# A gated mixer with feed-forward layer on 8 cores: the transposes between the two stages, six of eight moved from the DMA queue to TensorE

### What does this kernel compute?

```python
def reference(x, Wq, Wv, Wg, Wo, beta, ln_g, ln_b, w_gate_up, w_down):
    # x: (4, 2048, 2048) float32, 16 heads of 128, 8192 inner columns
    q, v = x @ Wq, x @ Wv
    s = scan(lambda prev, vt: sigmoid(beta) * prev + vt, v)   # along the sequence
    y = layernorm(q * s) * ln_g + ln_b
    a = (y * silu(x @ Wg)) @ Wo
    x = layernorm(x + a)                                      # second norm
    gate, up = split(x @ w_gate_up.T)                         # 2048 -> 2 * 8192
    f = (silu(gate) * up) @ w_down.T                          # 8192 -> 2048
    return layernorm(x + f)
```

### Which lines change?

The branch that turned chunks 0 to 5 by DMA is taken out of `emit_ln2C`, so that the loop below it, which served chunks 6 and 7, serves all eight. The first gate matmul no longer waits for the transposing DMAs, of which there are none left.

```diff
@@ emit_ln2C
             mil[("l2nm", ci)] = tick(inst, "V")
 
-        if ci < NCH - 2 and KT >= 8:
-            @blk.scalar
-            def _(sc, ci=ci):
-                if ci == 0:
-                    sc.wait_ge(sT, mil[("gpdone", NPAN - 1)])
-                sc.wait_ge(sV, mil[("l2nm", ci)])
-                for dt in range(KT):
-                    mil[("l2tx", ci)] = dtick(sc.dma_start(
-                        tbuf[:, dt * TOK + ci * 128: dt * TOK + (ci + 1) * 128],
-                        bbuf[:, ci * D + dt * 128: ci * D + (dt + 1) * 128],
-                        transpose=True), "xt2")
-            return
 
         for g2 in range(ntg):
             idx0 = len(l2t_hist)
@@ emit_pair
                         dwait(t, mil[("gu_g", j)])
                         if j == 0:
                             t.wait_ge(sV, mil["x2T_done"])
-                            dwait(t, mil["x2T_dma"])
                     wtb(t, gbk)
```

### Where does the old version spend its time?

How to read it: one execution, slowest core, us unless ns; L and a number is a source line. 1 busy time by engine, 2 the same in 40 slices (tenths; PEclk the granted TensorE clock), 3 DMA queues, 4 the chain that set the end, 5 groups by cost and what they waited for, 6 DMA issues and landing times.

```text
span 2355.8 us, 25038 instructions; the slowest of 8 cores (2344.2 to 2355.8 us)
## 1 busy us (share of the span) xinstructions
PE 1904.3 (81%) x9655; PEld 960.8 (41%) x9802; DVE 564.9 (24%) x1255; ACT 343.1 (15%) x402; POOL 110.5 (5%) x230
## 2 busy tenths in 40 slices
PE   4898999721966104999999999999999999998860
PEld 2347864300744101444444444444444444443320
DVE  4222234678124300010111111111111111111154
ACT  0100025300001000222211211121121122110002
POOL 1000000000000000000000000000000000000000
PEclk9999999955977656999999999999999999999885
DMA  7652333500052211344633543343354344413113
GB/s 120 113 90 37 64 63 72 89 36 0 1 108 72 50 26 32 72 73 84 113 72 57 103 74 72 72 90 72 54 97 82 68 76 82 79 36 72 36 36 143
DMA packets 47811, 164.17 MB, mean 70 GB/s; under 512 B 19028, under 2 KB 19028, under 8 KB 37460
## 3 DMA queue, kind: packets, MB, share of 16 engines
q0 software_dynamic: 29744, 142.62, 33.6%
q1 hardware_dynamic: 2596, 16.79, 1.9%
q10 hardware_dynamic: 15360, 3.16, 0.7%
HBM read 293.62 MB, written 8.39 MB: 128 GB/s over the span
## 4 chain that ended last, share of the span: by engine, by line
PE 76%; DVE 8%; ACTq 5%; DMA 5%; issue 4%; ACT 2%; DVEq 0%; POOL 0%; POOLq 0%; SPq 0%
PE p L1092 19%; PE p L1123 19%; PE p L1186 18%; ACTq L902 5%; PE p L492 5%; PE p L981 5%; PE p L590 5%; PE p L370 4%; DMA warena<-wd_t 2%; DMA bbuf<-x_loc 2%; DVE sqscr L788 1%; DVE sqscr L790 1%; DVE qbuf L797 1%; DMA warena<-wo 1%; DVE mscr L1026 1%
## 5 line engine op out<-in xcount | busy, mean ns | idle before, releaser
L1092 PE MATMUL p<-tbuf,warena 128*128 128x512 bf16 x2006 | 462.6, 381 | 118.9 <-DMA tbuf<-bbuf 116.8
L1123 PE MATMUL p<-tbuf,warena 128*128 128x512 bf16 x2006 | 460.2, 379 | 2.2
L1092 PEld LDWEIGHTS p<-tbuf,warena 128*128 128x128 bf16 x2048 | 200.9, 98 | 360.1 <-issue 120.2
L1110 ACT ACT_TABLE_LOAD x128 | 164.2, 1283 | 1103.5 <-PE p L1092 1103.5
L1123 PEld LDWEIGHTS p<-tbuf,warena 128*128 128x128 bf16 x2048 | 200.4, 98 | 241.6
L1186 PE MATMUL p<-warena,vbuf 128*128 128x512 bf16 x1005 | 232.8, 391 | 38.6 <-DMA warena<-wd_t 29.6
L981 PE MATMUL p<-warena,qbuf 128*128 128x256 bf16 x1024 | 154.0, 301 | 135.1 <-DVE bbuf L995 79.6
L1186 PE MATMUL p<-warena,qbuf 128*128 128x512 bf16 x1004 | 221.1, 379 | 1.1
L981 PEld LDWEIGHTS p<-warena,qbuf 128*128 128x128 bf16 x1024 | 108.3, 106 | 182.2 <-issue 145.6
L1202 DVE TENSOR_TENSOR bbuf<-bbuf,p 128x512 bf16<-128x512 bf16 x128 | 88.0, 688 | 376.5 <-PE p L1186 376.5
L1186 PEld LDWEIGHTS p<-warena,vbuf 128*128 128x128 bf16 x1024 | 101.6, 100 | 169.1 <-issue 56.2
(11 more groups left out here) (125 smaller groups left out, 695.0 us busy)
## 6 DMA issues: line engine op xcount, KB each, us to landing
warena<-wgu_t POOLq DMA_DIRECT2D x128, 512.0 KB, 6.7
warena<-wd_t POOLq DMA_DIRECT2D x32, 1024.0 KB, 12.2
warena<-wq POOLq DMA_DIRECT2D x8, 1024.0 KB, 9.2
warena<-wv POOLq DMA_DIRECT2D x8, 1024.0 KB, 9.0
warena<-wg POOLq DMA_DIRECT2D x8, 1024.0 KB, 8.2
warena<-wo POOLq DMA_DIRECT2D x8, 1024.0 KB, 18.6
sscr<-x_loc SPq DMA_DIRECT2D x8, 1024.0 KB, 4.8
out_loc<-sscr SPq DMA_DIRECT2D x8, 1024.0 KB, 4.1
```

The lines of the kernel that those rows point to most:

```text
L1092: inst = t.matmul(p[gbk][:, 0:NT], warena[:, (j % 2) * GUSL + k * OPW + ot * 128: (j % 2) * GUSL + k * OPW + (ot + 1) * 128], tbuf[:, k * ...
L1110: inst = sc.activation(sscr[:, SIL_OFF + (gg % 2) * NT: SIL_OFF + (gg % 2 + 1) * NT], p[gbk][:, 0:NT], AF.Silu)
L1123: inst = t.matmul(p[ubk][:, 0:NT], warena[:, (2 + j % 2) * GUSL + k * OPW + ot * 128: (2 + j % 2) * GUSL + k * OPW + (ot + 1) * 128], tbuf ...
```

### How fast was the old version?

| what | value |
|---|---|
| time, median of 3 runs | 2366.57 us |
| time, lowest and highest of the 3 | 2364.66 and 2437.85 us |
| time of the profiled execution | 2357.51 us |
| its span, slowest core | 2355.8 us |
| its spans over all cores | 2344.2 to 2355.8 us |
| granted TensorE clock, mean of each core | 0.902 to 0.911 |
| TensorE busy with matmuls | 1904.3 us (81%) |
| VectorE busy | 564.9 us (24%) |
| ScalarE busy | 343.1 us (15%) |
| GpSimd busy | 110.5 us (5%) |

### What was predicted before the run?

The queue of 96 transposing DMAs was taken to bound the kernel where the change acts. Eight chunks ending at 823 us plus 8.4 us of weight load save 85.6 us from 2366.6 us: 2280 us, range 2266 to 2293 us.

### Faster or slower?

Change in run time: -3.8%.

| | before | after |
|---|---|---|
| median of 10 runs | 2363.97 us | 2277.78 us |
| ratio, 95% interval | | 0.9623 (0.9612 to 0.9634) |
| span of the profiled execution | 2355.8 us | 2270.8 us |
| spans over all cores | 2344.2 to 2355.8 us | 2258.4 to 2270.8 us |
| granted clock, mean of each core | 0.902 to 0.911 | 0.922 to 0.927 |

The kernel is 3.8% faster, and the time lies inside the forecast range. In some executions of these kernels one die shows a lower clock and takes longer; the ratios leave these executions out, and so do the times named in the last experiment, while all medians contain them.

What follows compares the result with a forecast made beforehand.

Steps and rivals of the forecast that it cites:

- The queue bounds the stretch, and nothing else holds the first gate matmul.: Before the first gate matmul: 96 serial DMAs take 125.65 us, TensorE idles 116.75 us; its weights come far earlier.
- Eight chunks at 4.28 us end at about 823 us.: Transposes on TensorE and VectorE: eight chunks from 788.82 us, 4.28 us each with normalisation and copies, end at about 823 us.
- The weights are requested only then and add 8.4 us: first matmul at 831.5 us.: After the last transpose: weights requested at some 823 us, landing 8.4 us later, first gate matmul at about 831.5 us.
- 85.6 us saved, nothing downstream gives it back.: First gate matmul at 831.5 instead of 917.1 us saves 85.6 us; what follows keeps its sequence and pace.
- Slower only if the idle was what lets the feed-forward stage keep its clock.: Feed-forward stage: without the idle, clock falls from 1.00 to 0.93, adding 105 us, kernel about 2386 us; held unlikely.

Runs made afterwards that it cites:

- the last experiment: The kernel before with its 96 transposing DMAs kept but begun earlier, from SyncE's queue beside the Wo matmuls: 2272.75 and 2274.98 us, ratio about 0.962.

### Why was the prediction right?

**The main cause.** The kernel before lost its time in a serial queue of 96 small transposing DMAs with nothing to run beside it. They were issued one after another for 125.65 us, 1.309 us each, and TensorE stood idle for 116.75 us until the last had landed. Halving their number took the time from the first DMA to the first gate matmul from 127.4 to 65.1 us. Leaving all 96 in the changed kernel, issued by SyncE and with no engine held up by them, cost nothing (ratio to before 0.9614, 0.9596 to 0.9633, against 0.9623, 0.9612 to 0.9634, without them). So it was the wait for the queue, and not the traffic. Nor was it the clock: the feed-forward stage had the granted clock 1.00 for hundreds of microseconds in both kernels.

**"The queue bounds the stretch, and nothing else holds the first gate matmul."** Right. Its idle time fell from 116.75 us to 8.06 us, and what now ends it is the load of the weights.

**"Eight chunks at 4.28 us end at about 823 us."** Right: the copies of the first chunks stand 4.28 us apart, and the last copy ends at 823.22 us. Chunks 6 and 7 of the kernel before had shown the price of the path by TensorE and VectorE in full, since each chunk there waits for its own normalisation, its transposes and its copies in turn, and nothing of one chunk hides behind another. VectorE stands idle for 1.37 us of each 4.28 us; normalising a chunk ahead could save up to 8 x 1.37 = 11 us, an estimate from these rows that no run tried.

**"The weights are requested only then and add 8.4 us: first matmul at 831.5 us."** Right in kind, 1.7 us too late. The sum put the request at the end of the last copy, at 823.1 us, though the last transpose was said to end a microsecond earlier; it went out at 822.32 us, and the matmul started 7.5 us later, at 829.84 us. The 8.4 us were the median landing of loads that had run beside the transposing DMAs, and after the change the median is 7.9 us. With the request moved to the end of the last matmul by Wo, the first gate matmul followed the last copy by 0.25 us and not by 6.62 us, at 2267.78 us in all: the load was the whole of this term.

**"85.6 us saved, nothing downstream gives it back."** Right. On the slowest core the start moved by 87.3 us and the span by 85.0 us; over the eight cores the start moved by 86.5 us in the mean. The ratio of 0.9623 makes it 89.1 us (86.5 to 91.7 us), so the forecast was 1 to 6 us short. What was lost on the slowest core between the start and the end lies behind the last gate matmul, where waits for down weights vary from core to core by 5.7 us in the kernel before and by 5.0 us in the changed one.

**"Slower only if the idle was what lets the feed-forward stage keep its clock."** It wasn't. After the change the stage has the granted clock 1.00, the 2.4 GHz level, from 836 to 1700 us, and TensorE is busy for 398.05 us in 400, as before.

**What the prediction didn't say.** It priced the queue by its measured length and never asked why a DMA took 1.309 us. It reads as if transposing by DMA were the fault; it was the form and the place. While the small DMAs ran alone they kept the 16 DMA engines only 12.3% busy, so the pace was not set by the bytes. With one DMA of 128 by 2048 for a chunk in place of sixteen, five of them went by in 12.6 us, and the kernel took 2266.08 us, ratio 0.9585 (0.9568 to 0.9601), a little better than with all chunks on TensorE. With all 96 small DMAs kept but begun at 701 us, beside the matmuls by Wo, from SyncE's queue, two executions took 2272.75 and 2274.98 us, ratio about 0.962, the same as the changed kernel. The Trainium skill, page "VectorE: DVE Perf Modes", section "The three transpose paths", gives 1309 ns for a 128 by 128 bf16 transpose by DMA. The trace agrees, 125.65 us for 96. The same section of the Trainium skill puts that path near 90% of the DMA bandwidth, and the page "Advanced Engine Details and Errata" of the Trainium skill, section "X-Bar Transpose (TRN2)", calls such DMAs as fast as regular ones. At this size the trace contradicts both: 32 KB in 1.309 us are 25 GB/s, while the loads of the weights moved 188 GB/s from 825 to 836 us of the changed kernel. At 128 by 2048, 512 KB in 2.5 us are 209 GB/s, as fast as those loads.

### What carries over to other kernels?

Read a series of small DMAs as a serial queue, count times price of one, and ask what runs beside it; if the next stage waits for the last one, the whole product is on the path. There are three ways out, and here they were worth about the same: another engine that is idle, one wide instruction in place of many, or an earlier start beside work that doesn't need the result. When a wait goes, look at what was hidden behind it (here a weight load, 6.4 us of it exposed because it was asked for too late) and move that request up in the same step.

### What did the runs show of the hardware?

- The price of a small transposing DMA went by the instruction and not by the bytes: 1.309 us for 128 by 128 (32 KB), but 2.5 us from one start to the next for 128 by 2048 (512 KB), which is 25 against 209 GB/s. The small ones kept the 16 DMA engines 12.3% busy, the wide ones 85.4%.
- The pace of the small ones hardly depended on the queue or on what ran beside them: from the first start to the last of the 96 it took 124.4 us from ScalarE's queue with TensorE idle, 126.9 us from SyncE's queue beside the Wo stage, and 130.4 us from SyncE's queue beside the feed-forward stage.
- Transposing DMAs and loads beside each other land later. Of the wide ones four landed in about 5 us, the fifth, just before 2 MB of weights were asked for, in 9.5 us, and the sixth in 18.3 us, while those weights took 12.7 us and not 7.9 us; the DMA engines were 85% busy with the two. The small ones landed after 8.8 us in the median while the weights came in (800 to 812 us of the kernel before), and after 2.4 us when alone. Which of the two holds up the other was not tried.
